# Four edits where a layer's left-over sums are written, fetched back and used

## What was changed

The last share of ten columns becomes one of five, and the one ahead of it takes seven (there are six shares now). The additions of the last four groups come at lags of 5, 4, 3 and 3 in place of 6. The fetches are counted in groups of 1, 2, 4, 7 and 11 pairs in place of five groups of five. On GpSimd and VectorE the two branches for inputs past the plan stand inside one on the sum of both counts, and on VectorE they move to the last quad of the dense part. For these shapes the last groups' columns give: the share (12, 20) is written behind the gather of group 158, (5, 12) behind that of group 164, (0, 5) behind the last addition.

```diff
-SHARES = [(40, 50), (30, 40), (20, 30), (10, 20), (0, 10)]
+SHARES = [(40, 50), (30, 40), (20, 30), (12, 20), (5, 12), (0, 5)]
+LEFT_STARTS = [0, 1, 3, 7, 14, HALF]
...
-        turns = sb("turns", [1, 1], I32)
+        turns = sb("turns", [1, 2], I32)
+        either_i = turns[0:1, 1:2]
...
+        def joined_at(g, span):
+            return group_at(g, span) + (SUM_LAG if g < NG - 4 else max(SUM_LAG // 2, NG + 1 - g))
...  # gpsimd
-                with pool.If(rest > 0):
-                    ...
-                with pool.If(more > 0):
-                    ...
+                with pool.If(either > 0):
+                    with pool.If(rest > 0):
+                        ...
+                    with pool.If(more > 0):
+                        ...
                 wait(pool, "lf_sc", (l + 1) * (16 * len(SHARES)))
                 for j in range(HALF):
                     for a in range(2):
                         i = a * HALF + j
                         nc.gpsimd.indirect_dma_start(Lv[:, a, j, :], None, left,
-                                                     bass.IndirectOffsetOnAxis(ap=rank_i[:, i:i + 1], axis=0)).then_inc(l_ld[j // 5], 16)
+                                                     bass.IndirectOffsetOnAxis(ap=rank_i[:, i:i + 1], axis=0)).then_inc(l_ld[sum(j >= s for s in LEFT_STARTS) - 1], 16)
...  # vector, once
-            nc.vector.tensor_copy(turns[0:1, :], upto_f[0:1, ROUND - 1:ROUND]).then_inc(S["turns_done"], 1)
+            step(nc.vector.tensor_copy(turns[0:1, 0:1], upto_f[0:1, ROUND - 1:ROUND]))
+            nc.vector.scalar_tensor_tensor(either_i[0:1, :], turns[0:1, 0:1], 1.0, extra[0:1, :], ALU.mult, ALU.add).then_inc(S["turns_done"], 1)
...  # vector, dense part
-                        due.setdefault((k + SUM_LAG) // 2, []).append((g, 1))
+                        due.setdefault(joined_at(g, span) // 2, []).append((g, 1))
...
                             greatest(n, i)
+                            if c == NCH - 1 and i == QUADS - 1:
+                                with dve.If(either > 0):
+                                    with dve.If(rest > 0):
+                                        columns_past_the_plan()
+                                    with dve.If(more > 0):
+                                        further_rounds(l)
...
-                            if c * QUADS + i == quad_of(end + SUM_LAG) + 1:
-                                with dve.If(rest > 0):
-                                    columns_past_the_plan()
-                                with dve.If(more > 0):
-                                    further_rounds(l)
...  # vector, node part
-                    if j % 5 == 0:
-                        wait(dve, l_ld[j // 5], l * 160 + FOUND + 160)
+                    if j in LEFT_STARTS:
+                        at = LEFT_STARTS.index(j)
+                        of_group = 32 * (LEFT_STARTS[at + 1] - j)
+                        wait(dve, l_ld[at], l * of_group + FOUND + of_group)
```

More of the change, by code:

```diff
@@ L921, in _ @@
             rest = pool.value_load(turns[0:1, 0:1], min_val=0, max_val=REST)
+            either = pool.value_load(either_i[0:1, 0:1], min_val=0, max_val=REST + E // ROUND)
             with pool.Fori(0, LAYERS) as l:
@@ new lines, in _ @@
+                with pool.If(either > 0):
+                    with pool.If(rest > 0):
+                        with pool.Fori(0, rest) as i:
+                            wait(pool, "idx_ready", l * rest + i + RT + 1)
+                            nc.gpsimd.indirect_dma_start(rows[:, 0, :], None, table,
+                                                         bass.IndirectOffsetOnAxis(ap=idx[:, 0:1], axis=0)).then_inc(S["gathered"], 16)
+                        wait(pool, "added", (l + 1) * rest + RT + 1)
+                        for share in range(len(SHARES)):
+                            write(share, "lf_rest")
+                        wait(pool, "lf_rest", (l + 1) * (16 * len(SHARES)))
+                    with pool.If(more > 0):
+                        with pool.Fori(0, more) as k:
+                            with pool.Fori(0, BIG_TILES) as t:
+                                n = (l * more + k) * BIG_TILES + t
+                                wait(pool, "big_ready", n + 1)
+                                nc.gpsimd.indirect_dma_start(big[0], None, windows,
+                                                             bass.IndirectOffsetOnAxis(ap=big_win, axis=0)).then_inc(S["big_found"], 16)
+                                with pool.Fori(0, ROUND // BIG_GROUP) as q:
+                                    wait(pool, "big_next", n * (ROUND // BIG_GROUP) + q + 1)
+                                    for c in range(BIG_GROUP):
+                                        nc.gpsimd.indirect_dma_start(rows[:, c, :], None, table,
+                                                                     bass.IndirectOffsetOnAxis(ap=big_idx[:, c:c + 1], axis=0)).then_inc(S["big_rows"], 16)
+                                wait(pool, "big_added", (n + 1) * ROUND + 1)
+                                nc.gpsimd.inc_swdge_sem([S["big_found"], S["big_rows"]], [16, 16 * ROUND], mode="sub")
+                                pool.sem_inc(S["big_reset"])
+                        for share in range(len(SHARES)):
+                            write(share, "lf_more")
+                        wait(pool, "lf_more", (l + 1) * (16 * len(SHARES)))
@@ L1324, in _ @@
             rest = dve.value_load(turns[0:1, 0:1], min_val=0, max_val=REST)
+            either = dve.value_load(either_i[0:1, 0:1], min_val=0, max_val=REST + E // ROUND)
             dve.wait_ge(S["paid"], 1)
```

## The program it belongs to

```python
def _pna_layer(h, src, dst, ...):
    msg = jnp.concatenate([h[src], h[dst]], axis=1) @ WM + bM
    s = segment_sum(msg, dst);  mean = s / deg
    var = relu(segment_sum(msg * msg, dst) / deg - mean * mean)
    mx, mn, std = segment_max(msg, dst), segment_min(msg, dst), sqrt(var + 1e-30)
    agg = concatenate([mean, mx, mn, std, var, s], axis=1)
    h_neigh = concatenate([agg, agg * amp, agg * att], axis=1)   # amp, att from log(deg + 1)
    hu = (concatenate([h, h_neigh], axis=1) @ WU + bU) / sqrt(n)
    hm = leaky_relu(batchnorm(hu) @ Wmix + bmix, 0.01)
    return relu(batchnorm(hm + h)) + h
```

## Where the time went without the edit

| | |
|---|---|
| time, median of 3 | 3762.94 us (3759.68 to 3765.64) |
| span of the profiled execution | 3753.1 us |
| VectorE busy | 3027.9 us (81%) |
| TensorE busy | 3045.5 us (81%) |
| GpSimd busy | 2264.2 us (60%) |
| fetches back (L995), 200 | 976 ns each, 59.7 us idle before 196 of them (0.30 us each) |
| write of a share (L944), 20 | GpSimd waited 44.7 us for the last additions and 26.5 us for the writes to land, 4 times each |

### Profiler output for the unedited kernel

How to read it: one execution, slowest core, us unless ns; L and a number is a source line. 1 busy time by engine, 2 the same in 40 slices (tenths; PEclk the granted TensorE clock), 3 DMA queues, 4 the chain that set the end, 5 groups by cost and what they waited for, 6 DMA issues and landing times.

```text
span 3753.1 us, 84273 instructions
## 1 busy us (share of the span) xinstructions
PE 3045.5 (81%) x26848; PEld 1805.3 (48%) x26848; DVE 3027.9 (81%) x5955; ACT 1821.6 (49%) x4172; POOL 2264.2 (60%) x2221
## 2 busy tenths in 40 slices
PE   0044798888787899999988799999978799999976
PEld 0022344444445755555547545555557455545564
DVE  6599788888887798888877788888877888888875
ACT  3301344444443665555545555555545655555544
POOL 6400757777775157777764177777761477777650
PEclk9997898989998999999999899999999999999987
DMA  7001887777787056666673266666670465666640
GB/s 220 18 0 30 268 272 251 258 255 257 259 287 276 20 177 187 193 187 198 207 247 100 70 189 193 186 189 198 214 240 21 138 196 188 189 199 202 235 151 35
DMA packets 237978, 675.71 MB, mean 180 GB/s; under 512 B 83871, under 2 KB 101003, under 8 KB 234827
## 3 DMA queue, kind: packets, MB, share of 16 engines
q1 hardware_dynamic: 126673, 426.42, 34.4%
q0 software_dynamic: 78400, 192.26, 17.6%
q10 hardware_dynamic: 32618, 54.15, 4.2%
HBM read 523.47 MB, written 153.60 MB: 180 GB/s over the span
## 4 chain that ended last, share of the span: by engine, by line
issue 28%; DVE 21%; POOL 19%; DMA 16%; PE 10%; ACT 5%; DVEq 1%; ACTq 1%; POOLq 0%; SPq 0%
POOL rows L952 16%; DMA rows<-table,lists 13%; PE bank L1985 3%; DVE scr L1458 3%; DVE accL L1535 3%; DVE scr L1467 2%; POOL accL L908 1%; DMA RE<-by_chunk 1%; PE bank L1899 1%; PE bank L1970 1%; DVE accL L1531 1%; DVE RE L1239 1%; ACT bank L656 1%; POOL accL L995 1%; DVE accL L1195 1%
## 5 line engine op out<-in xcount | busy, mean ns | idle before, releaser
L952 POOL DMA_INDIRECT rows<-table,lists x1828 | 1873.9, 1025 | 671.9 <-issue 514.5
L1899 PE MATMUL bank<-RE,split 125*64 125x482 bf16 x15600 | 1728.4, 371 | 27.4 <-ACT scr L632 25.3
L1899 PEld LDWEIGHTS bank<-RE,split 125*64 125x64 bf16 x15600 | 896.8, 111 | 761.8 <-issue 44.0
L1887 PE MATMUL bank<-RE,split 127*64 127x482 bf16 x7800 | 924.2, 373 | 206.1 <-DVE scr L1467 180.7
L656 ACT ACTIVATE bank<-bank 128x964 f32<-128x964 f32 x624 | 576.2, 923 | 647.7 <-DVE scr L1458 636.8
L675 ACT ACTIVATE split<-rows,masks 128x128 f32<-128x128 f32 x1828 | 597.0, 390 | 546.9 <-DMA rows<-table,lists 283.4
L1887 PEld LDWEIGHTS bank<-RE,split 127*64 127x64 bf16 x7800 | 433.8, 111 | 611.0 <-DVE scr L1467 248.1
L1458 DVE TENSOR_TENSOR scr<-scr,bank 128x964 f32<-128x964 f32 x624 | 691.8, 1109 | 36.5 <-ACT scr L651 16.7
L1467 DVE TENSOR_TENSOR scr<-scr,bank 128x964 f32<-128x964 f32 x624 | 691.2, 1108 | 5.6 <-ACT bank L656 3.0
L1530 DVE TENSOR_TENSOR accL<-accL,rows 128x192 f32<-128x192 f32 (+2 forms) x664 | 225.5, 340 | 341.3 <-DMA rows<-table,lists 329.8
L1535 DVE TENSOR_TENSOR accL<-accL,split 128x384 f32<-128x384 f32 (+2 forms) x664 | 343.6, 518 | 33.2 <-ACT split L675 31.7
(11 more groups left out here) (292 smaller groups left out, 2650.2 us busy)
## 6 DMA issues: line engine op xcount, KB each, us to landing
RE<-ohd SPq DMA_DIRECT2D x395, 602.5 KB
RE<-by_chunk SPq DMA_DIRECT2D x130, 602.5 KB
ohd<-RE SPq DMA_DIRECT2D x130, 602.5 KB, 4.4
rows<-table,lists POOLq DMA_INDIRECT x1828
left<-accL POOLq DMA_DIRECT2D x20, 1280.0 KB
dense_d<-scr ACTq DMA_DIRECT2D x104, 241.0 KB
split<-dense_d ACTq DMA_DIRECT2D x16, 625.0 KB, 5.9
table<-accL SPq DMA_DIRECT2D x18, 448.0 KB
```

The source lines that it names most:

```text
L952: nc.gpsimd.indirect_dma_start(ring[:, b * GC + k, :], None, table, bass.IndirectOffsetOnAxis(ap=lists[:, c:c + 1], axis=0)).then_inc(col_ ...
L1887: ins = nc.tensor.matmul(pair_bank(i, k)[half(k), 0:CH], split[0:NP + 2, k, q, 0:D], columns_of(k, NP + 2), start=q == 0, stop=q == 2)
L1899: ins = nc.tensor.matmul(SB[h * D:(h + 1) * D, 0:CH], split[0:NP, k, q, h * D:(h + 1) * D], columns_of(k, NP), start=k == 0 and q == 0, st ...
```

## A guess before measuring

VectorE's wait for the first fetched sums, 35.3 us over four layers, was taken to bound each layer's end. Shrinking it to about 1 us saves 4 x 7.5 = 30 us, giving 3733 us, range 3724 to 3746.

## Timing with the edit

Run time stayed within half a per cent, down by 0.26%.

| | before | after |
|---|---|---|
| time, median of 20 | 3755.16 us | 3745.57 us |
| ratio, with its 95% interval | | 0.9974 (0.9964 to 0.9984) |
| span of the profiled execution | 3753.1 us | 3757.4 us |

The kernel became faster by 0.26%, some 10 us; 30 us had been forecast. With 20 executions in place of three the median of before is 3755 us. The two profiled spans can't be set against each other: the execution profiled after took 3759.46 us, 14 us over the median of its kernel, while the one profiled before lies near its median. What can be compared is each layer's end inside the traces.

What follows compares the result with a forecast made beforehand.

Steps and rivals of the forecast that it cites:

- What bounds the layer's end: Between dense and node part: VectorE idles until the first left-over sums are fetched, 8.8 us a layer, shrinking to about 1.
- the later groups: Node part's fetches: at 1.25 us each, pair 7's 28 fetches bind, so pair 0 may effectively start at 1175.6 to 1176.
- The last share: Last write before the fetches: half as large, estimated at 5 us where ten columns (1,280 KB) took 7.26 us.
- Closer additions: End of the chain before the fetches: the last addition moves up two slots, to about 1159.5, 3 us.
- The branches: VectorE's branches in the dense part: moving them changes VectorE's time by tenths.
- Memory traffic: 896 KB written ahead of the last gathers: at most 1 us a layer; strongest counter-case about 10, ending at 3772 us.

## Looking back

### Why the forecast of 30 us met only a third of it

**What bounds the layer's end: right.** The forecast said that VectorE stands idle between dense part and node part until the first sums are fetched back, 8.8 us a layer, and that this wait would shrink to about 1 us. At pair 0 it did: 35.3 us in four waits became 0.5 us a layer or less.

**The step that failed: the later groups.** The forecast took it that the fetches go on landing 2.7 us after issue, at 1.25 us each, and that pair 7 is the one to bind. The rate held. The landing did not. Some 7 to 8.5 us after the dense part's end the SyncE queue issues five reads of 602.5 KB of the next layer's one-hot matrices. Pair 3 needs the 14th fetch. In the second layer that was issued at 1981.81 us, 1.1 us behind the start of those reads, and its data took 7.13 us; with 2.7 it would have landed at 1984.5, before VectorE was ready for pair 3 at 1984.8. Pair 3 waited 4.5, 4.8 and 6.2 us in three of the four layers. In the remaining one, the third, the 14th fetch went out 0.5 us ahead of the reads and pair 3 did not wait for it. The stretch from pair 0 to pair 24 grew by 21.7 us in sum, against 33.6 us won at pair 0.

**This is the main cause, and shown.** With those reads held back until pair 7, and nothing else altered, the changed kernel took 0.9922 of the time before (interval 0.9896 to 0.9948) instead of 0.9974: 29 us, close to the 30 of the forecast, in place of 10. The stretch from pair 0 to 24 fell back to within 2 us of before. The same hold in the kernel before changed nothing that can be measured (0.9992, interval 0.9981 to 1.0003), since there the ten fetches that pair 0 waited for were all issued before the reads, and the next group was needed only 20.6 us after they had started (second layer). The change moved an early deadline into a burst that had always been there. Four kernels with the finer groups and the reads in their old place were run, 16 layers: in the 14 where the 14th fetch was issued behind the start of the reads pair 3 waited 4.0 to 6.2 us for fetches, and in the two where it was issued ahead of them it did not.

The Trainium skill, "DMA: Bandwidth & Descriptors", section "Issuing engines are not separate DMA queues", says that transfers started by ScalarE, SyncE or GpSimd run on the same 16 DMA engines and interleave. The trace agrees: in the second layer, over 10 us from the reads' start, SyncE's queue had 67.1% of the engines' time and GpSimd's queue 22.8%.

**TensorE's clock added to it.** In each of those 14 layers, and in none of the other 18 recorded, the granted clock fell to 0.50 (1.2 of 2.4 GHz) for 3.4 or 6.8 us, beginning between 0.4 us ahead of pair 3's start and 4.2 us behind it. In the second layer TensorE had been busy for 2.8 of the 4.7 us of pair 3's wait. In the slow stretch behind that it ran 23 matmuls in 6.0 us of busy time, against 46 in 6.3 us at full speed in the third layer. The way from pair 3 to pair 6 became 2.8, 1.9 and 0.9 us longer than before in the first, second and fourth layer, and no longer in the third. The forecast had no term for that. What it costs by itself was not isolated; it went away together with the wait.

**The two halves.** With the finer groups alone in the kernel before the ratio was 0.9978, and with groups of five in the changed kernel, so with everything but the finer groups, 0.9982. Each half by itself measured 7 or 8 us and both together 10. Pair 3's wait fits that, but the three intervals overlap, so the sum of the halves is not shown to be cut.

**The last share: mis-sized, and its worth open.** The forecast gave a write of half the size 5 us instead of 7.3. GpSimd waited 27.5 us for the four last writes, 6.9 us each, against 26.5 before. Beside them run the reload of the dense result and the other loads of the dense part's end. With shares of ten put back in the changed kernel the wait was 31.2 us, 0.9 us a layer more, and the ratio 0.9994. But other traces with the large write show less than those with the small one, so not even the 0.9 is sure, and nothing shows the forecast's 2.3. The first fetch went out 9.5 to 7.5 us ahead of the dense end; 10.6 had been forecast.

**Closer additions: in part.** Adding the last groups' sums two slots earlier had been put at 3 us a layer. GpSimd's wait for the last additions fell from 44.7 to 28.0 us in sum. With the closer additions kept and the shares of ten put back it was 37.4, so 7.3 us, 1.8 a layer, go with the closer additions, and the other 9.4 us with the share that is now written ahead of the last gathers, as far as single traces tell. Against the dense end the last addition came 6.2, 0.6, 2.0 and 1.6 us earlier.

**The branches: wrongly sized, without effect.** The forecast put them at tenths, from the first layer, and did not see that VectorE stood idle 3.0 to 4.1 us beside them in the other three. With the branches back in their place in the changed kernel that idle time did not return, and the ratio was 0.9979, the changed kernel's within the intervals, so their place alone doesn't set it. Its cause stays open. In the kernel before, pair 0 waited for the fetches and not for the dense part, so it is likely, though not shown, that the idle time cost nothing there.

**Memory traffic.** The forecast named the added write ahead of the last gathers as its risk and looked at the stretch before the dense end. The collision was real, but 7 to 8.5 us behind that end, with another queue's reads.

**The range.** It was 3724 to 3746 us, counted from a median before of 3763. That 3745.57 falls inside is luck: the median before came down to 3755 with more executions, and the same gain from 3763 would have ended at 3753. The sum was also a little loose: 8.8 us less the 1 us that was to remain is 7.8 a layer, 31 us, and not 30.

### What to carry to other kernels

When a wait for a whole group is split into smaller ones, each new deadline has to be checked against everything that the DMA queues start in its window, also transfers that cost nothing before because nobody was in a hurry. Follow not only the first consumer but the first few: here pair 0 was served in time, and pair 3, due 11 us later, was not. A read of the next layer's data can be held back by one wait: beside the change that line was worth some 19 us here, twice the change itself, and in the kernel before nothing that could be measured.

### What the runs showed of the hardware

- An indirect fetch of 128 rows that lands 2.7 to 3.4 us after its issue ahead of five reads of 602.5 KB from another queue took 7.1 us when it was issued 1.1 us behind their start. GpSimd's own pace around it hardly changed, 1.25 to 1.37 us a fetch.
- The size of the last write does not settle the time until the first fetch. From the write's issue to the first fetch, over four layers, 28.8, 26.3, 26.4 and 33.5 us passed in four kernels with 1,280 KB, and 29.8, 31.1, 30.8 and 29.5 in four with 640 KB.
- After a late fetch TensorE was slower for a while: when pair 3 had been held up in the second layer, the granted clock was 0.50 for 6.8 us, and pairs 4 and 5 waited 1.3 and 2.3 us for TensorE's products, against 0.7 and 0.8 us before.
